# Selective scan in a five-stage model on one core: preparation in blocks of 128 partitions, and z with its SiLU moved ahead of the scan loop

### Which function is being tuned?

```python
def _L0_attn_ref(x, W_in, W_x, W_dt, b_dt, A_log, D, W_out):   # x: normalized tokens
    xz = x @ W_in
    xp, z = jnp.split(xz, 2, axis=-1)                # 384 and 384 columns
    Bm, Cm = jnp.split(xp @ W_x, 2, axis=-1)         # 64 and 64
    dt = jax.nn.softplus(xp @ W_dt + b_dt)           # 384
    A = -jnp.exp(A_log)                              # 64
    # step t: h = exp(dt_t * A) * h + (dt_t * x_t) * B_t;  y_t = sum over states of h * C_t
    y = _selective_scan(xp, dt, A, Bm, Cm) + xp * D
    y = y * jax.nn.silu(z)
    return y @ W_out
```

### What was edited?

The preparation takes the inner channels as three blocks of 128 partitions (KB) in place of four of 96 (KI). The dt bias is loaded as three columns by small DMAs of its own. TensorE waits for W_in alone ahead of the x projection, and for the other weights ahead of the dt projection. x is copied from blocks of 128 into blocks of 96 by six DMAs, for D*x. TensorE projects z ahead of the loop, eight groups of four matmul instructions, and ScalarE applies SiLU from PSUM, four groups after the last logarithm and four between the parts of the second half of dt. The first step's spread waits for all eight, and GpSimd starts the loop once the third parts of all of dt are made. Gates run one per image from image 2 on.

```diff
+    KB = DI // 128
@@ TensorE
-                pe.wait_ge(s_w, 8 * 16)
+                pe.wait_ge(s_win, 16)
                 pe.wait_ge(L["out"], L["base"] + 2)
                 for p in range(2):
-                    for m in range(KI):
+                    for m in range(KB):
                         project_x(p, m)
-                pe.wait_ge(s_xp, KI)
-                for i in range(KI):
+                pe.wait_ge(s_w, 10 * 16)
+                pe.wait_ge(s_xp, KB)
+                for i in range(KB):
                     project_dt(0, i)
...
                 for p in range(2):
                     for which in range(2):
                         project_bc(p, which)
+                pe.wait_ge(s_v, 2 * KB)
+                for m in range(KI):
+                    project_z(0, m)
                 pe.wait_ge(s_bc, 4)
-                pe.wait_ge(s_v, 2 * KI)
+                for m in range(KI):
+                    project_z(1, m)
+                pe.wait_ge(s_z, 2 * KI)
                 pe.wait_ge(s_sel, 20)
                 spread(0)
...
-                    if z_job(n) is not None:
-                        project_z(z_job(n))
@@ ScalarE
+                def silu_z(p, m):
                     a, b = HALVES[p]
+                    act.wait_ge(s_pj, PZ + KI * p + m + 1)
+                    act.activation(silu[:, m, a:b], half_bank(m, 1 - p)[0:P], ACT.Silu).then_inc(s_z, 1)
...
-                for i in range(KI):
+                for i in range(KB):
                     softplus_ln(1, i)
-                act.activation(y_tok[0:P, 0, 0:1], a_neg[0:P, :], ACT.Exp)
+                for m in range(KI):
+                    silu_z(0, m)
                 for which in range(2):
                     copy_bc(0, which)
                 copy_b(0)
                 x_part(0, MID)
                 for which in range(2):
                     copy_bc(1, which)
-                for i in range(KI):
+                for i in range(KB):
                     part_hi(1, i)
+                    silu_z(1, i)
                     if i:
                         part_mid(1, i - 1)
-                part_mid(1, KI - 1)
+                silu_z(1, KI - 1)
+                act.activation(y_tok[0:P, 0, 0:1], a_neg[0:P, :], ACT.Exp)
+                part_mid(1, KB - 1)
                 x_part(1, HI)
...
-                    if n in SILU_AT:
-                        p = SILU_AT.index(n)
-                        half = silu[:, :, HALVES[p][0]:HALVES[p][1]]
-                        act.wait_ge(s_z, (KI + 1) * p + KI)
-                        act.activation(half, half, ACT.Silu).then_inc(s_z, 1)
@@ GpSimd
                 x_rest(0, R1)
                 x_rest(0, LO)
-                gated = 0
+                pool.wait_ge(s_lo, 2 * KB)
                 for n in range(ALL):
...
-                    if b >= GATES_FROM and c in (1, 5) and gated <= min(b - 2, HB - 1 if b < SILU_AT[1] // STEPS + 1 else B):
-                        gate_y(gated)
-                        gated += 1
-                for b in range(gated, B):
+                    if b >= 2 and c == 1:
+                        gate_y(b - 2)
+                for b in range(B - 2, B):
                     gate_y(b)
@@ SyncE
+                def blocks_of_96(first, last):
+                    at = first
+                    while at < last:
+                        n = min(P - at % P, 128 - at % 128)
+                        sp.dma_start(yT[at % P:at % P + n, at // P, 0:TOK],
+                                     xp[at % 128:at % 128 + n, at // 128, :]).then_inc(s_y96, 16)
+                        at += n
```

More of the change, by code:

```diff
@@ L418, in build_scan_block @@
     ROUNDS = (0, 3, 6, 8, CT)
-    ORDER = (0, 2, 1, 3)
     XR = 64
+    KB = DI // 128
     BY_DMA = STEPS - 2
-    XC = BY_DMA * GRP - P
+    XC = BY_DMA * GRP
+    NXC = DI // 2 - XC
     NX = 2 * (STEPS - BY_DMA)
[L424 to L428, removed]
+    bc_d = nc.dram_tensor("bc_rows", [B, 3 * DI, T], BF16).ap()
+    x_d = nc.dram_tensor("x_rows", [B, DI, T], F32).ap()
+    xr_d = nc.dram_tensor("x_part_rows", [B, 6, NXC, T], BF16).ap()
     with ExitStack() as ctx:
@@ L436, in build_scan_block @@
         c_diag = sb("c_diag", [128, 2, CG * TILES])
-        parts = sb("parts", [P, 3, KI, TOK], BF16)
-        x_parts = sb("x_parts", [P, 3, 2, TOK], BF16)
+        parts = sb("parts", [128, 3, KB, TOK], BF16)
+        x_parts = sb("x_parts", [128, 3, 2, TOK], BF16)
+        l = sb("l", [128, KB, TOK])
+        b_dt = sb("b_dt", [128, KB])
         xs = sb("xs", [128, STEPS, COLS])
@@ L455, in within_states @@
             return flat.rearrange("p (k u f) -> p k u f", k=shape[0], u=shape[1])
[L457 to L460, removed]
+        w_dt = within_states(0, 0, KB, DI)
+        w_b = within_states(0, KB * DI, KB, 2, NS)
+        w_c = within_states(0, KB * (DI + 2 * NS), KB, 2, NS)
+        v, e, xp = (within_states(1, i * KB * TOK, KB, TOK) for i in range(3))
         dt = e
-        l = silu
         dtx = l
         s_w = sem("scan_weights")
-        s_wout = sem("wout_loaded")
+        s_win = sem("w_in_loaded")
+        s_y96 = sem("wout_and_x_in_blocks_of_96")
         s_sel = sem("sel_set")
@@ L552, in _ @@
             def _(sp):
-                sp.dma_start(w_in[:, :, :], A["L0_attn_W_in"].rearrange("(k p) d -> p k d", p=P)).then_inc(s_w, 16)
-                sp.dma_start(w_dt, A["L0_attn_W_dt"].rearrange("(k p) d -> p k d", p=P)).then_inc(s_w, 16)
-                wx = A["L0_attn_W_x"].rearrange("(k p) d -> p k d", p=P)
+                sp.dma_start(w_in[:, :, :], A["L0_attn_W_in"].rearrange("(k p) d -> p k d", p=P)).then_inc(s_win, 16)
+                sp.dma_start(w_dt, A["L0_attn_W_dt"].rearrange("(k p) d -> p k d", p=128)).then_inc(s_w, 16)
+                for m in range(KB):
+                    sp.dma_start(b_dt[:, m:m + 1],
+                                 A["L0_attn_b_dt"][128 * m:128 * (m + 1)].rearrange("(n a) -> n a", a=1)).then_inc(s_w, 16)
+                wx = A["L0_attn_W_x"].rearrange("(k p) d -> p k d", p=128)
                 for u in range(2):
@@ L560, in _, with store_x, x_stored @@
                     sp.dma_start(w_c[:, :, u, :], wx[:, :, NS:2 * NS]).then_inc(s_w, 16)
[L561 to L568, removed]
+                sp.dma_start(w_out[:, :, :], A["L0_attn_W_out"].rearrange("(k p) d -> p k d", p=P)).then_inc(s_y96, 16)
+                def store_x(p, m):
+                    n = 128 if m < KB - 1 else DI // 2 + XC - 128 * m
+                    sp.wait_ge(s_dtc, dt_chain(DTX, KB * p + m + 1))
+                    sp.dma_start(x_d[HB * p:HB * (p + 1), 128 * m:128 * m + n, :].rearrange("b p t -> p b t"),
+                                 dtx[0:n, m, HT * p:HT * (p + 1)].rearrange("p (b t) -> p b t", t=T)).then_inc(s_xw[m // 2], 16)
+                def x_stored(half, last):
+                    sp.wait_ge(s_xw[0], 32 * (half + 1))
+                    if last:
+                        sp.wait_ge(s_xw[1], 16 * (half + 1))
                 def store_rows(b):
-                    sp.wait_ge(s_lo, KI * (b // HB + 1))
-                    sp.dma_start(bc_d[b].rearrange("r p t -> p r t"),
+                    sp.wait_ge(s_lo, KB * (b // HB + 1))
+                    sp.dma_start(bc_d[b].rearrange("(x p) t -> p x t", p=128),
                                  parts[:, :, :, b * T:(b + 1) * T].rearrange("p i k t -> p (i k) t")
@@ L577, in store_x_rows @@
                     sp.wait_ge(s_xs, LO * (b // HB + 1))
-                    sp.dma_start(xr_d[b].rearrange("r p t -> p r t"),
-                                 x_parts[XC:P, :, :, b * T:(b + 1) * T].rearrange("p i u t -> p (i u) t")
-                                 ).then_inc(s_wr[b % 2], 16)
+                    for u in range(2):
+                        at = u * DI // 2 + XC - 128 * (u + 1)
+                        sp.dma_start(xr_d[b].rearrange("(i u) p t -> u p i t", u=2)[u],
+                                     x_parts[at:at + NXC, :, u, b * T:(b + 1) * T]).then_inc(s_wr[b % 2], 16)
+                def blocks_of_96(first, last):
[5 more added lines that the diff above has]
+                        at += n
                 def load_rows(b):
                     from_one(sp, s_pdt, STEPS * (b - 1))
-                    src = bc_d[b].rearrange("r (c g f) t -> g r c (f t)", c=C4, g=2)
+                    src = bc_d[b].rearrange("(r c g f) t -> g r c (f t)", r=ROWS, c=C4, g=2)
                     for g in range(2):
@@ L596, in load_x @@
                     for u in range(2):
-                        src = x_d[b, 2 * u:2 * u + 2].rearrange("m p t -> (m p t)")[at:at + 2 * COLS]
+                        src = x_d[b, u * DI // 2:(u + 1) * DI // 2].rearrange("p t -> (p t)")[at:at + 2 * COLS]
                         sp.dma_start(xs[u * NS:(u + 1) * NS, 2 * j:2 * j + 2, :].rearrange("p s f -> p (s f)"),
                                      src.partition_broadcast(NS)).then_inc(s_x[j], 16)
-                for i in range(KI - 1):
-                    store_x(0, i)
```

(100 more changed lines are left out.)

59 lines of the change are left out of this document (21 added, 38 removed).

### Where does the old version spend its time?

One profiled execution on the slowest core, in us unless ns is written; L12 is line 12 of the kernel. 1 busy time (PEld: TensorE's weight loads), 2 busy tenths in 40 slices (PEclk: granted clock), 3 DMA queues, 4 the chain that ended last, 5 costly groups with the idle time before them and its releaser, 6 DMA issues. The chain is left out here.

```text
span 768.5 us, 13151 instructions
## 1 busy us (share of the span) xinstructions
PE 582.9 (76%) x5107; PEld 420.9 (55%) x5107; DVE 484.8 (63%) x618; ACT 380.3 (49%) x614; POOL 415.2 (54%) x318
## 2 busy tenths in 40 slices
PE   1959625768576656676727899999998988579997
PEld 1636402223222222233427889999984765379995
DVE  5242789999799989999357574444212361557442
ACT  1234967677766676665245324444401454463440
POOL 1030069999799999999264415555504020254550
PEclk9959956566757756687758689999995898669997
DMA  7040559998969979883360023320000000222300
GB/s 157 2 99 0 97 105 213 194 200 180 187 147 192 188 156 191 179 190 80 82 176 1 0 72 89 91 70 0 0 1 1 1 3 3 73 57 74 87 0 25
DMA packets 62650, 70.39 MB, mean 92 GB/s; under 512 B 38424, under 2 KB 53828, under 8 KB 62596
## 3 DMA queue, kind: packets, MB, share of 16 engines
q1 hardware_dynamic: 61520, 68.97, 41.1%
q10 hardware_dynamic: 1076, 0.68, 0.4%
HBM read 66.79 MB, written 2.84 MB: 91 GB/s over the span
## 5 line engine op out<-in xcount | busy, mean ns | idle before, releaser
L1084 DVE TENSOR_TENSOR_SCAN hs<-PS,xs 128x888 f32<-128x888 f32 x128 | 245.7, 1984 | 10.9 <-POOL xs L979 6.9
L979 POOL TENSOR_TENSOR xs<-xs,bb 128x888 f32<-128x888 f32 x128 | 241.6, 1925 | 5.3 <-DMA xs<-x_rows 5.3
L1561 POOL TENSOR_TENSOR moe_hid_lo<-moe_hid,moe_hid_hi 128x592 fp32r<-128x592 f32 x72 | 109.3, 1542 | 120.5 <-ACT moe_hid_hi L1733 120.2
L901 ACT ACTIVATE PS<-PS,a_neg 128x864 f32<-128x864 f32 x128 | 123.6, 967 | 41.9 <-PE PS L684 41.5
L684 PE MATMUL PS<-rows_bc,sel 12*128 12x444 bf16 x256 | 60.2, 471 | 81.9 <-DVE hs L1084 70.5
L1739 ACT ACTIVATE moe_hid<-PS,VB 128x592 f32<-128x592 f32 x72 | 54.5, 756 | 115.9 <-PE PS L1606 107.1
L1606 PE MATMUL PS<-moe_x_hi,moe_w_hi 128*128 128x296 f32 x288 | 88.7, 318 | 18.9 <-issue 17.3
L1623 PE MATMUL PS<-moe_w_hi,moe_hid_hi 128*128 128x192 f32 (+1 forms) x360 | 100.8, 280 | 0.9 <-DVE moe_gT L1848 0.9
L1623 PE MATMUL PS<-moe_w_lo,moe_hid_hi 128*128 128x192 f32 (+1 forms) x360 | 100.6, 279 | 0.0
L1623 PE MATMUL PS<-moe_w_hi,moe_hid_lo 128*128 128x192 f32 (+1 forms) x360 | 100.4, 279 | 0.0
L709 PE MATMUL PS<-hs,c_diag 128*32 128x192 f32 x1184 | 95.2, 455 | 0.0
(11 more groups left out here) (257 smaller groups left out, 887.3 us busy)
## 6 DMA issues: line engine op xcount, KB each, us to landing
xs<-x_rows SPq DMA_DIRECT2D x96, 444.0 KB, 6.6
moe_w<-in_L_ffn_w SPq DMA_DIRECT2D x8, 576.0 KB, 5.6
moe_w<-in_L_ffn_w SPq DMA_DIRECT2D x8, 384.0 KB, 3.4
moe_w<-in_L_ffn_w SPq DMA_DIRECT2D x16, 192.0 KB, 4.0
moe_w<-in_L_ffn_W SPq DMA_DIRECT2D x8, 288.0 KB, 3.1
img<-in_x SPq DMA_DIRECT2D x3, 576.0 KB, 7.2
moe_w<-in_L_ffn_W SPq DMA_DIRECT2D x8, 192.0 KB, 2.4
moe_w<-in_L_ffn_W SPq DMA_DIRECT2D x16, 96.0 KB, 2.5
```

The lines of the kernel that those rows point to most:

```text
L901: act.activation(d, d, ACT.Exp, scale=a_neg[:, 0:1]).then_inc(s_da, 1)
L979: pool.tensor_tensor(x, x, bb[:, b % 2, :].unsqueeze(1).to_broadcast([128, GRP, T]), ALU.mult).then_inc(s_u, 1)
L1084: dve.tensor_tensor_scan(hs[:, b % 2, :, :, c].rearrange("p f t -> p (f t)"), decay_ps(n), xs[:, c, :], 0.0, ALU.mult, ALU.add).then_inc(s ...
L1561: pool.tensor_tensor(hid_p[s][1][:, m, :], hid[(s * MC + m) % 3][:, :], hid_p[s][0][:, m, :].bitcast(F32), ALU.subtract).then_inc(s_hlo, 1)
```

### What were the times without the change?

| | |
|---|---|
| runs | 768.2, 759.68, 767.12 us; median 767.12 us |
| profiled execution | 770.42 us, span 768.5 us, granted TensorE clock 0.788 |
| TensorE matmul, VectorE, ScalarE, GpSimd busy | 582.9, 484.8, 380.3, 415.2 us |
| scans (line 1084), 128 | 245.7 us busy, 1984 ns mean, 10.9 us idle before them |
| dt*x times B (line 979), 128 | 241.6 us busy, 1925 ns mean, 5.3 us idle before them |

### What did the forecast say?

Bounds: serial preparation up to the first scan at 108.01 us, then VectorE, scanning eight steps in 15.28 us. Sum: 7 + 8.9 - 2.5, about 13 us off 767, so 754 us, 8 in 10 between 744 and 763.

### What happened to the run time?

The kernel now needs 1.5% less time.

The changed kernel takes 754.11 us (median of 751.74 to 754.37); the kernel before, timed on the same chip, 764.53 us (759.68 to 768.2). The ratio is 0.985, with an interval of 0.981 to 0.990. Timed a second time beside the kernel before it took 757.55 us against 766.69 us, ratio 0.987 (0.979 to 0.996). The 766.69 us, as the ratio, are of fast executions alone; with its two slow ones, 774.55 and 775.6 us, the kernel before has a median of 769.92 us there.

The account below looks back on a forecast made before the run.

Parts of the forecast that it names:

- a first scan 7 us earlier: Preparation: with fewer, wider blocks, z in front and GpSimd's wait, the first scan starts some 7 us earlier than 108.01 us.
- gaps of 8.9 us that leave the loop: Scan loop: gaps of 5.03 us (gate waiting for SiLU), 2.84 us (table loads) and about 1 us of small ones go.
- 2.5 us given back: Start of the loop: GpSimd enters without its lead of two steps, and two remainders of x delay scans by about 2.5 us.
- the dt projection fell: Preparation: the dt projection goes from 64 matmul instructions in 16.11 us to 36, about 9 us.
- the second logarithm ends: Preparation: the end of the second logarithm was put 8 us earlier.
- the 4 us for GpSimd's wait: Ahead of the loop: the wait removes VectorE's 4.47 us subtraction beside GpSimd's first multiplications, where others take 0.45; about 4 us.
- the 5 us put down for z: Preparation: z's second half follows an idle stretch and lies on the path, with one more table load; about 5 us.

### Why was the prediction right, and which of its terms was not?

The forecast was 754 us, 13 us off, as the sum of a first scan 7 us earlier, gaps of 8.9 us that leave the loop, and 2.5 us given back when GpSimd enters the loop without a lead. Measured: 754.11 and 757.55 us, 10.4 and 9.1 us under the kernel before. That the first lies within 0.2 us of the forecast is luck: the gain was smaller than forecast, and the kernel before, which the forecast took at 767 us, was itself faster when the two were timed together (764.53 us). The mechanisms are right but for one term.

**The main cause: z, its SiLU and its table loads have left the scan loop, and that is worth 9.8 us of VectorE's time.** From the last scan of image 2 to the end of the last scan the kernel before takes 214.1 and 214.0 us in two traces, the changed kernel 204.1 and 204.3. With z put back into the loop and all else as changed, this stretch took 213.7 us; with z ahead in the kernel with blocks of 96 it took 204.8 us. So this part belongs to z, its SiLU and its gates, which were moved together. The forecast read it from the trace (5.03 us behind a gate that waited for SiLU, 2.84 us behind table loads, about 1 us of small gaps while two gates per image ran) and was short by under 1 us.

**The second cause: three blocks of 128.** Counted from the start of the block, the first scan comes at 54.9 and 54.6 us in place of 62.9 and 62.7, 8 us earlier (forecast 7). With z ahead and GpSimd's wait in both, it comes at 64.4 us with blocks of 96 and at 54.8 us with blocks of 128. An instruction on 128 partitions took what one on 96 had taken (254 and 252 ns for a matmul of the dt projection, 0.47 and 0.46 us for the operations of VectorE behind it), and there are fewer: the dt projection fell from 16.11 us for 64 to 9.13 us for 36 (forecast about 9), and the second logarithm ends 9.7 us earlier from the block's start (forecast 8). Of this about 0.7 us is not the blocks': in the kernel before and in the one with z ahead and blocks of 96 the x projection began 9.9 us after the block's start, behind a load of W_x that it did not need; the changed kernel waits for W_in alone there and began at 9.2 us. The forecast had no term for that wait.

**What fell: the 4 us for GpSimd's wait.** The forecast took the 4.47 us of one subtraction of VectorE, which ran beside GpSimd's first two products, for time on the path, and credited the new wait with it. In the kernel before it probably was on the path: ScalarE's next cast stood 4.20 us for it. But the credit and the 5 us put down for z are not separate terms, because both stand in the same stretch. With z ahead ScalarE waits there for the second half of z from TensorE, in the second trace of the changed kernel three times ahead of a SiLU:

```profile
88.53 0.41 ACT L856 ACTIVATE silu<-PS 96x296 f32<-96x296 f32 x1 [2.04 <-PE PS L678]
...
90.50 0.41 ACT L856 ACTIVATE silu<-PS 96x296 f32<-96x296 f32 x1 [1.23 <-PE PS L678]
...
92.48 0.41 ACT L856 ACTIVATE silu<-PS 96x296 f32<-96x296 f32 x1 [0.90 <-PE PS L678]
```

Slow operations of VectorE fit beside these waits. With GpSimd's wait taken out of the changed kernel, two of them took 2.17 and 2.07 us where 0.47 is usual, and the first scan still came at 53.8 us from the block's start, about 1 us earlier than with the wait. So with z ahead the wait gives nothing. The sum held because the second logarithm came 1.7 us earlier than forecast, while behind it 1.7 us were lost where the forecast had 1 (5 for z, less 4 for the wait). What the wait is worth with z in the loop no run shows. The Trainium skill (SBUF — State Buffer, "Who interferes with whom") says that a VectorE instruction with two SBUF inputs contends with a GpSimd instruction that reads SBUF, over a pair of ports that one of them holds exclusively; these rows agree, since the two operations took 1.7 and 1.6 us longer beside two GpSimd products, and these took 2.14 us each where 1.92 is usual.

**z on the path: about 4.3 us, forecast 5.** With z back in the loop the first scan came at 50.4 us in place of 54.8; it was then held by the rows of dt that come through DRAM, so the 4.3 us are the difference of two paths and not the price of z by itself. The second half of z is the piece on the path: its 16 matmul instructions began after TensorE had been idle for 5.48 us and took 7.34 us, where the first half took 4.15 us. The granted clock was 0.50 (1.2 GHz) from 87.2 to 91 us and 1.00 (2.4 GHz) in the first half:

```profile
77.60:81.70 4.10, 4.10 (x17) 2.42 (x15) 2.49 (x7) 3.68 (x8) 1.30 (x1) 1.00 0.44 51
87.20:91.00 3.80, 3.79 (x8) 2.32 (x9) 2.57 (x6) 1.03 (x3) 0.72 (x1) 0.50 0.74 163
```

(The last three columns of the changed kernel's stretches are the granted clock, the DMA engines' share and GB/s.) The Trainium skill (TensorE: Matmul & The Clock Gate, "What's actually happening") has the 2.4 GHz as a level that is released by activity and lost when the engine idles; the two stretches agree.

**What is given back at the start of the loop: 2.5 us forecast, 3.5 us measured on average.** From the first scan to the last of image 2 the kernel before took 44.9 and 46.4 us, the changed one 47.1 and 51.2. Both traces have the two gaps that were forecast, of 1.38 and 0.82 us, with GpSimd without a lead (the first by way of ScalarE, which waited for GpSimd's first remainder of x). The second trace has three more, of 1.43, 1.16 and 1.57 us, which were not forecast: GpSimd waits there for dt*x from DMA. The dt*x loads issued from 98 to 135 us landed after a median of 6.8 us in the kernel before and 7.3 and 9.0 us in the changed one, so an earlier first scan is partly taken back by its loads. Why they land later is not shown: the DMA engines are busy 1.10 of the time from 115 to 125 us in the kernel before and 0.95 in the changed one, but also 0.92 to 0.97 from 160 to 190 us, where no scan waits. With z back in the loop the first scan came 12 us before that of the kernel before and the loss was 9 us. In the kernel without GpSimd's wait, issuing the stores of image 3 behind the third load of image 1 did not help: the gap there went from 3.39 to 5.08 us. The load that GpSimd waited for was in both the first of image 1, issued ahead of those stores.

**The two causes together.** From the start of the block to the end of the last scan the kernel before took 321.9 and 323.1 us, the changed one 306.1 and 310.1: 14.4 us less on average, made of 8 us ahead of the first scan, 3.5 us given back and 9.8 us in the loop. Behind the last scan nothing changed: 401.5 and 403.0 us before, 401.7 and 401.7 after. From the start of the block to the end of the last scan the kernel with z back in the loop took 318.8 us and the one with z ahead and blocks of 96 took 315.9 us. By these single traces the blocks alone take off 3.7 us and z ahead alone 6.6 us; beside the other half they take off 7.8 and 10.7 us. So z ahead is the larger part either way, though the start of the loop alone differs by 4 us between two traces of one kernel.

**Open.** The medians differ by 10.4 and 9.1 us, the traces of the block by 14.4. The kernel before was profiled at 770.42 and 773.15 us, while some of its timed executions took 760 to 765; one execution, of the kernel with z back in the loop, had the stages behind the scan 9 us shorter (392.8 us), with the same matmuls of the first mixture of experts at 271 ns in place of 285. That kernel's ten times fall into two groups, 754 to 759 and 764 to 768 us, and this execution, of 757.73 us, is of the first; its median of 761.91 us lies between them and ranks the blocks alone (9.1 us under the kernel before) above z ahead alone (6.9 us), against the traces. That such executions are more frequent in the sample of the kernel before would explain the difference, but it is not shown.

### What carries over to other kernels?

Work that fills an idle engine inside a loop is not free if the loop's bottleneck waits for it even once: read the few long gaps of the bottleneck engine, name what ended them, and take that out. An instruction that is slow beside another engine is worth time only if it still lies on the chain that ends the stage when the rest of the change is in; do not credit its removal and charge new work in the same stretch as if the two were separate. And look at what a stage will meet when it starts earlier: here the start of the loop took back 3.5 of 8 us, part of it in waits for loads that landed late. Before blaming what stands in a queue, check which load the waiting instruction needs and when that one was issued.

### What did the runs show of the hardware that was not expected?

A DMA issue on SyncE can itself hold the queue: the two small stores of a part of the rows, issued in 1.07 us at 102 us in the changed kernel, took 4.66 us at 110 us in its second trace, 4.98 us without GpSimd's wait and 7.60 us with the stores moved, and what stood behind them in the queue went out later by that much. Busy DMA engines alone do not tell when: in the first trace of the changed kernel the same two took 1.32 us at 110 us and 1.68 us at 127 us, with a share of 0.97 (105 to 115 us) and 1.08 (125 to 135 us). And the stages that the change does not touch took 400.3 to 403.0 us in seven traces and 392.8 us in one.
